# Identity products on TensorE, a split embedding, a later weight reload and a flat last sum in a four-layer vision tower

### What is the reference?

```python
patches = _patchify(x)                                   # (16, 36, 768)
h = concat(class_emb, patches @ W) + pos_emb             # (16, 37, 192)
# A linear attention, B attention with low-rank experts, C attention with normed q and k (softmax over columns),
# D attention and a three-branch MLP, E polynomial attention, F an int8 product, G attention:
h = h + block(layernorm(h))                              # block by block
# H, for every row with its two experts e and gates g:
y = sum(g[e] * (gelu(n @ W1[e] + b1[e]) @ W2[e] + b2[e]))  # n = layernorm(h), W1: 192x768, W2: 768x192
out = h + y
```

### What does the change do?

- 74 identity products are added at 13 places of TensorE's program, each ahead of a wait; in the gate of block H a bias product also comes behind the wait.
- The embedding becomes two phases, E (products and eviction) and P (transposes back), and the start of ORDER puts E of half 1 between P of half 0 and its next phase. ScalarE no longer waits for the parameters and constants before it evicts the embedding; the identity is loaded by a DMA of its own.
- The spare tiles' W1 is loaded again once four tiles' first products are done past the buffer's number (LAG), and not after one; W1's second part comes in rows of 384 values instead of three pieces of 128, with the banks of the hidden rows renumbered to fit.
- h is stored to DRAM and read back as 128 even rows of 888 values; the two addends are read in that shape, in two halves, by the queues of SyncE and ScalarE, and each half is added and stored by itself.

```diff
-IDLE_CUM, IDLE_SLOT, IDLE_ROWS = 9, 6, 12
-
-
-PHASES = ([("tok", "P")]
+LAG = 4
+HALVES = MT // 2
+IDLE_CUM, IDLE_SLOT, IDLE_ROWS = 9, 6, 15
+IDLE_DX, IDLE_AD, IDLE_S, IDLE_P, IDLE_Q, IDLE_Z, IDLE_BACK = (5, 3), 5, 8, 8, 5, 4, 10
+
+
+PHASES = ([("tok", "E"), ("tok", "P")]
...
-ORDER = ("01000010101101101010110010000101010101010010100110110111001010011011010101011001001010100110110110101001010100110110010111")
+ORDER = ("0010100010101101101010110010000101010101010010100110110111001010011011010101011001001010100110110110101001010100110110010111")
...
-        return [("tokT", c) for c in cs] + [("tok", c) for c in cs]
+        return [("tokT" if ph == "E" else "tok", c) for c in cs]
...
-        low_y, high_y = xn, xy[:, 0].rearrange("p a c d -> p (a c) d")[:, 0:BLOCKS]
+        flat = T * D // 128
+        spread = xy[:].rearrange("p a b c d -> p (a b c d)")
+        low_y, high_y, h_flat = (spread[:, flat * x:flat * x + flat] for x in range(3))
...
                 sp.dma_start(w1b[b], w1[e][:, 0]).then_inc(w1_loaded[b], 16)
                 for i in range(2):
                     r = slice(64 * i, 64 * i + 64)
-                    sp.dma_start(w1h[b][r].rearrange("p (x n) -> p x n", n=128),
-                                 w1[e][r, 1].rearrange("p (x i n) -> p i x n", i=2, n=128)[:, i]).then_inc(w1_loaded[b], 16)
+                    sp.dma_start(w1h[b][r], w1[e][r, 1, HID // 2 * i:HID // 2 * (i + 1)]).then_inc(w1_loaded[b], 16)
...
             for j in range(SPARE):
                 e = sp.value_load(tile_of[0:1, 0, j:j + 1], min_val=0, max_val=NE - 1)
                 b = j % WSETS
-                sp.wait_ge(fc1_done, MT * (j + 1))
+                sp.wait_ge(fc1_done, MT * (j + LAG))
+                sp.wait_ge(fc2_done, j + 1)
                 load_w1(e, b)
-                sp.wait_ge(fc2_done, j + 1)
                 load_w2(e, b)
 
-            sp.wait_ge(sent, 16 * TILES)
+            for c in range(PAIRS // 2):
+                sp.wait_ge(*evacuated(("eb", c)))
             for q in range(2):
                 for n, a, z in PIECES:
-                    sp.dma_start(oct_blocks(low_y, q, n)[a:z], oct_rows(rows_y[0:T], q, n)[a:z]).then_inc(low_back, 16)
-            for q in range(2):
-                sp.wait_ge(summed, 2 * q + 2)
-                for n, a, z in PIECES:
-                    sp.dma_start(oct_rows(out, q, n)[a:z], oct_blocks(h, q, n)[a:z]).then_inc(stored, 16)
-            sp.wait_ge(stored, 16 * 8)
+                    sp.dma_start(oct_rows(rows_h, q, n)[a:z], oct_blocks(h, q, n)[a:z]).then_inc(h_stored, 16)
+            sp.wait_ge(h_stored, 16 * 8)
+            sp.dma_start(h_flat, even(rows_h)).then_inc(h_back, 16)
+
+            sp.wait_ge(sent, 16 * TILES)
+            sp.dma_start(low_y[:, 0:HALF], even(rows_y[0:T])[:, 0:HALF]).then_inc(low_back[0], 16)
+            sp.dma_start(low_y[:, HALF:], even(rows_y[0:T])[:, HALF:]).then_inc(low_back[1], 16)
+            sp.wait_ge(summed, 1)
+            sp.dma_start(even(out)[:, 0:HALF], h_flat[:, 0:HALF]).then_inc(stored, 16)
+            sp.wait_ge(stored, 32)
...
-            act.dma_start(cst[:], consts).then_inc(loaded["consts"], 16)
+            act.dma_start(ident, consts[:, 0:128]).then_inc(loaded["ident"], 16)
+            act.dma_start(cst[:, 128:], consts[:, 128:]).then_inc(loaded["consts"], 16)
...
             act.wait_ge(zeroed, ZEROED)
-            act.wait_ge(loaded["params"], 16)
-            act.wait_ge(loaded["consts"], 16)
             for n, ph, q in SCHEDULE:
                 ps = range(P8 * q, P8 * q + P8)
                 kind = KIND.get(n)
-                if n == "tok":
+                if (n, ph) == ("A", "T") and q == 0:
+                    act.wait_ge(loaded["params"], 16)
+                    act.wait_ge(loaded["consts"], 16)
+                if (n, ph) == ("tok", "E"):
...
-                    sc.activation(hT[b][:, m], PS[2 * b + m % 2][:, TILE * (m // 2):TILE * (m // 2) + TILE], ACT.Gelu,
+                    sc.activation(hT[b][:, m], PS[2 * b + m // HALVES][:, TILE * (m % HALVES):TILE * (m % HALVES) + TILE], ACT.Gelu,
...
             act.wait_ge(sent, 16 * TILES)
-            for q in range(2):
-                for n, a, z in PIECES:
-                    act.dma_start(oct_blocks(high_y, q, n)[a:z], oct_rows(rows_y[T:2 * T], q, n)[a:z]).then_inc(high_back, 16)
+            act.dma_start(high_y[:, 0:HALF], even(rows_y[T:2 * T])[:, 0:HALF]).then_inc(high_back[0], 16)
+            act.dma_start(high_y[:, HALF:], even(rows_y[T:2 * T])[:, HALF:]).then_inc(high_back[1], 16)
+            act.wait_ge(summed, 2)
+            act.dma_start(even(out)[:, HALF:], h_flat[:, HALF:]).then_inc(stored, 16)
...
-            for c in range(PAIRS // 2):
-                dve.wait_ge(*evacuated(("eb", c)))
-            dve.wait_ge(low_back, 16 * 8)
-            dve.wait_ge(high_back, 16 * 8)
-            for c in range(PAIRS // 2):
-                x, y, z = part(low_y, c), part(high_y, c), part(h, c)
-                link(v.tensor_tensor(x, x, y, ALU.add))
-                v.tensor_tensor(z, z, x, ALU.add).then_inc(summed, 1)
+            dve.wait_ge(h_back, 16)
+            for x, half in ((0, slice(0, HALF)), (1, slice(HALF, flat))):
+                dve.wait_ge(low_back[x], 16)
+                link(v.tensor_tensor(h_flat[:, half], h_flat[:, half], low_y[:, half], ALU.add))
+                dve.wait_ge(high_back[x], 16)
+                v.tensor_tensor(h_flat[:, half], h_flat[:, half], high_y[:, half], ALU.add).then_inc(summed, 1)
...
-                    return PS[2 * (j % 2) + m % 2][:, TILE * (m // 2):TILE * (m // 2) + TILE]
+                    return PS[2 * (j % 2) + m // HALVES][:, TILE * (m % HALVES):TILE * (m % HALVES) + TILE]
 
                 for m in range(MT):
-                    mm(hidden(m), w1b[j % WSETS][:, 128 * m:128 * m + 128], xT[j % 2][:, 0], start=(m < 2), stop=False)
-                for m in range(MT):
-                    r = slice(64 * (m % 2), 64 * (m % 2) + 64)
-                    mm(hidden(m), w1h[j % WSETS][r, 128 * (m // 2):128 * (m // 2) + 128], xT[j % 2][r, 1],
-                       start=False, stop=(m >= MT - 2)).then_inc(fc1_done, 1)
+                    mm(hidden(m), w1b[j % WSETS][:, 128 * m:128 * m + 128], xT[j % 2][:, 0], start=(m % HALVES == 0), stop=False)
+                for x in range(HALVES):
+                    for i in range(2):
+                        r = slice(64 * i, 64 * i + 64)
+                        mm(hidden(x + HALVES * i), w1h[j % WSETS][r, 128 * x:128 * x + 128], xT[j % 2][r, 1],
+                           start=False, stop=(x == HALVES - 1)).then_inc(fc1_done, 1)
...
-                if n == "tok":
+                if (n, ph) == ("tok", "E"):
...
+                if (n, ph) == ("tok", "P"):
                     if q == 0:
-                        pe.wait_ge(loaded["consts"], 16)
+                        pe.wait_ge(loaded["ident"], 16)
...
                 if (n, ph) == ("A", "F"):
+                    if q == 0:
+                        keep_busy(("q", n, q, 0), 3)
+                        pe.wait_ge(loaded["consts"], 16)
                     wait_evacuated(("nT", n, q, 0), ("nT", n, q, 1))
...
                 if (n, ph) == ("A", "O"):
+                    if q == 1:
+                        keep_busy(("o", n, cs[0]), 4)
                     wait_evacuated(("q", n, q, 0), ("q", n, q, 1))
...
                 if ph == "Z":
+                    if (n, q) == ("G", 1):
+                        keep_busy(("oT", n, q, 0), IDLE_Z)
                     wait_evacuated(*[("o", n, c) for c in cs])
...
                 if (n, ph) == ("H", "G"):
+                    keep_busy(("gate", n, q), 3)
                     ps = start_job(("gate", n, q))
                     hg = prm("h_gate").rearrange("p (k e) -> p k e", k=3)
+                    wait_evacuated(("nT", n, q, 0), ("nT", n, q, 1))
                     mm(ps[0:GR, 0:OB * NE], ones[:, 0:GR], hg[0:1, 2].unsqueeze(1).broadcast_to([1, OB, NE]), start=True, stop=False)
-                    wait_evacuated(("nT", n, q, 0), ("nT", n, q, 1))
...
+                    keep_busy(("eb", cs[0]), 3)
...
+                    keep_busy(("dx", q), IDLE_DX[q])
                     wait_evacuated(("dT", q))
...
                 if ph == "F" and n != "A":
+                    if (n, q) == ("B", 1):
+                        keep_busy(("k", n, q, 0), IDLE_AD)
                     wait_evacuated(("nT", n, q, 0), ("nT", n, q, 1))
...
                 if ph == "S":
+                    if (n, q) == ("C", 0):
+                        keep_busy(("s", n, 0), IDLE_S)
                     wait_evacuated(*[(a, n, q, s) for s in range(2) for a in "kq"])
...
                 if (n, ph) == ("F", "P"):
                     if q == 0:
+                        keep_busy(("int", cs[0]), IDLE_Q)
                         pe.wait_ge(wconv, 1)
                     pe.wait_ge(*nq_ready.at((q, 1)))
...
 
+                    if (n, q) == ("G", 1):
```

(16 more changed lines are left out.)

### What did one profiled run look like?

How to read it: one execution, slowest core, us unless ns; L and a number is a source line. 1 busy time by engine, 2 the same in 40 slices (tenths; PEclk the granted TensorE clock), 3 DMA queues, 4 the chain that set the end, 5 groups by cost and what they waited for, 6 DMA issues and landing times.

```text
span 538.9 us, 9339 instructions
## 1 busy us (share of the span) xinstructions
PE 469.0 (87%) x3640; PEld 398.6 (74%) x3640; DVE 261.9 (49%) x718; ACT 174.2 (32%) x427; POOL 89.0 (17%) x154
## 2 busy tenths in 40 slices
PE   4679998898989898999999998899699867999970
PEld 4656676598867787878775878688689766999960
DVE  3137744554638537765362557567656611222212
ACT  0122223321143344444373431554221122233320
POOL 1030010001101110101100002410012376111220
PEclk9779959999989979999999999899967888999995
DMA  7920000000003000000000710043511035894003
GB/s 288 271 62 2 0 1 1 1 1 2 1 1 85 2 1 1 2 2 1 0 1 0 213 53 2 0 144 122 178 35 34 16 103 172 265 281 143 10 0 101
DMA packets 19431, 35.01 MB, mean 65 GB/s; under 512 B 2819, under 2 KB 12963, under 8 KB 19194
## 3 DMA queue, kind: packets, MB, share of 16 engines
q1 hardware_dynamic: 16906, 30.74, 19.2%
q0 software_dynamic: 1632, 2.59, 1.7%
q10 hardware_dynamic: 850, 1.09, 0.6%
HBM read 32.03 MB, written 3.13 MB: 65 GB/s over the span
## 4 chain that ended last, share of the span: by engine, by line
PE 76%; DVE 11%; issue 5%; ACT 3%; DMA 3%; SPq 1%; ACTq 1%; POOL 0%; POOLq 0%; DVEq 0%
PE bank L1418 10%; PE bank L1365 8%; PE bank L1455 7%; PE bank L1398 6%; PE bank L1624 6%; PE bank L1442 4%; PE bank L1711 4%; PE bank L1670 3%; PE bank L1445 3%; PE bank L1685 3%; PE bank L1657 2%; PE bank L1407 2%; PE bank L1470 2%; PE bank L1640 1%; PE bank L1379 1%
## 5 line engine op out<-in xcount | busy, mean ns | idle before, releaser
L558 POOL TENSOR_TENSOR rstd<-rstd_tmp,minus_half 111x3 f32<-111x3 f32 x20 | 17.2, 859 | 322.4 <-DVE rstd_tmp L880 322.4
L1418 PE MATMUL bank<-arena 96*111 96x192 f32 (+1 forms) x320 | 56.8, 327 | 0.0
L1365 PE MATMUL bank<-constants 128*128 128x128 f32 x380 | 54.8, 311 | 0.0
L1365 PEld LDWEIGHTS bank<-constants 128*128 128x128 f32 x380 | 53.2, 225 | 1.6 <-issue 1.0
L1418 PEld LDWEIGHTS bank<-arena 96*111 96x111 f32 (+1 forms) x320 | 52.1, 175 | 2.5 <-issue 2.3
L1398 PE MATMUL bank<-nT,arena 96*96 96x296 f32 (+1 forms) x144 | 42.5, 443 | 3.8 <-DVE nT L895 2.6
L1455 PE MATMUL bank<-arena,et 128*128 128x192 f32 x204 | 40.9, 355 | 3.0 <-ACT et L838 3.0
L1455 PEld LDWEIGHTS bank<-arena,et 128*128 128x128 f32 x204 | 35.9, 205 | 5.7 <-ACT et L838 3.8
L1624 PE MATMUL bank<-arena,qT 96*64 96x222 f32 (+1 forms) x320 | 37.0, 389 | 2.9 <-ACT qT L774 2.1
L1398 PEld LDWEIGHTS bank<-nT,arena 96*96 96x96 f32 (+1 forms) x144 | 24.5, 175 | 17.2 <-issue 7.3
L917 DVE TENSOR_TENSOR vblk<-bank,constants 111x384 f32<-111x384 f32 x40 | 21.8, 555 | 29.4 <-PE bank L1418 21.1
(11 more groups left out here) (261 smaller groups left out, 789.6 us busy)
## 6 DMA issues: line engine op xcount, KB each, us to landing
arena<-in_w SPq DMA_DIRECT2D x17, 576.0 KB, 4.5
arena<-in_w SPq DMA_DIRECT2D x17, 384.0 KB
arena<-in_w SPq DMA_DIRECT2D x34, 96.0 KB
arena<-in_patches SPq DMA_DIRECT2D x4, 606.0 KB, 8.1
arena<-in_c SPq DMA_DIRECT2D x2, 576.0 KB, 10.7
arena<-in_wpack SPq DMA_DIRECT2D x2, 576.0 KB
arena<-in_wpack SPq DMA_DIRECT2D x1, 1152.0 KB
arena<-in_wpack SPq DMA_DIRECT2D x1, 1008.0 KB
```

What stands on the lines that cost most here:

```text
L1365: mm(PS[b][:, 0:128], ident, ident, start=True, stop=True)
L1418: last = mm(o, nrep[q][k][0:96 + k, im], w(n + "_qkv", k, 2 * D, D), start=(k == 0), stop=(k == 1 and n != "B"))
```

### How long did it take before?

| what | us |
|---|---|
| median of 3 runs (lowest, highest) | 540.79 (540.55, 542.2) |
| the profiled execution, its own time | 540.65 |
| its span in the profile | 538.9 |
| TensorE busy in it | 469.0 (87%) |
| TensorE's weight loads | 398.6 (74%) |
| VectorE, ScalarE, GpSimd busy | 261.9, 174.2, 89.0 |
| mean granted clock of TensorE | 0.918 |

### What happened to the run time?

Run time went down by 5.5%.

The changed kernel takes 510.91 us (508.29 to 514.35 in 10 runs) against 540.67 us (538.86 to 547.05) of the kernel before beside it: a ratio of 0.945, 95% interval 0.942 to 0.948, or 29.8 us less. The profiled execution spans 507.0 us instead of 538.9, with a mean granted clock of 0.972 instead of 0.918. Runs of some of these kernels scatter with the granted clock: the ten of the changed kernel leave out one of 517.23 us, at a mean clock of 0.956, the times of the experiments are medians of all runs with lowest and highest beside them, and the ratios leave out runs like that one.

What follows compares the result with a forecast made beforehand. TensorE was taken to set the time nearly everywhere, by its products at the clock they are granted. Gains of 5, 3, 2, 6 and 4.5 us sum to 20.5, from 540.8 to about 520 us; 509 to 531 holds 8 times in 10.

Steps and rivals of the forecast that it cites:

- the start: Embedding: without ScalarE's parameter wait, transposes and half 1's products move under the transfers before the clock falls; 5 us.
- the hand-over to block B: 67 to 80 us, TensorE busy 12.34 of 13 us at clock 0.50; at 1.00 about 6 us; counted 3 us.
- the small holes of blocks C to H: Smaller waits of TensorE in blocks C to H, where identity products were added; counted 2 us.
- the expert tiles: TensorE idles while weight reloads share the DMA engines; reloads held back by four tiles free the first tiles: 6 us.
- the end: After ScalarE's seven serial loads and eight additions: two issues and four flat additions, half under the second load, save 4.5 us.
- The fear that 74 products would push real work aside: Rival: products don't fit their holes, clock falls elsewhere, reloads come too late; about 545 us; slower had 0.04.
- both waits of TensorE: Expert tiles: TensorE idle 3.4 us of 437 to 445 and 2.9 us of 451 to 456, at clock 0.79.

### Why was the prediction right, and which terms were off?

The prediction was 520 us in a range of 509 to 531, as a sum of five gains: 5 us at the start, 3 at the hand-over to block B, 2 in the small holes of blocks C to H, 6 in the expert tiles and 4.5 at the end. Measured were 510.9 us: inside the range and in the forecast direction, with 29.8 us gained instead of 20.8. That is 1.9 us from the lower end of the range, with the start, the holes and the end larger than forecast and the tiles smaller: the range held, but only just, and with its largest term off by a factor of three.

**The main cause is TensorE's granted clock, held up by the added identity products.** With these products alone the kernel before went from 539.9 to 523.7 us. With them cut from 128 columns to 16 in the changed kernel, every instruction and wait in place, it took 522.1 us (515.0 to 533.8), 11 us more. The mean granted clock says the same: 0.918 before, 0.957 with the products alone, 0.972 after. In the Trainium skill, TensorE: Matmul & The Clock Gate, section "What's actually happening", the throttled clock is the default and activity releases it. The traces agree that work holds the clock up: twelve products of block B's gate take 1.14 us in the changed kernel, at 1.00 (2.4 GHz), and 2.10 us once the 20 products added in blocks A and B are taken out, where stretches fall to the lower level (1.2 GHz; mean clock 0.59 from 50 to 62 us and 0.73 from 62 to 75). They agree for the default too where no work is left: in the last 17.0 us of the kernel before, without a product, the mean clock is 0.61.

- **The step that failed: block B and the small holes were put at 3 + 2 us; the identity products brought 16.** The mechanism was right, its size was not. I priced one low stretch (67 to 80 us) at half of what it could give back and treated the others as small, but from 390 to 420 us, in blocks G and H, the clock was 0.73, and from 180 to 210 us, behind block C's first products, 0.89. With the products alone 6.6 us came before block C, 5.0 in blocks C and D, 4.4 from there to the first tile. A better bound stood in the profile: a mean clock of 0.918 over 538.9 us is 44 us of missing clock, of which 7 were in the tail (17.0 us at 0.61), where TensorE has no work. It is a bound and not a price: with the products alone it fell by 22 us and the span by 16.9. After the whole change it is 0.028 x 507.0 = 14 us.
- **The fear that 74 products would push real work aside was unfounded in sum.** Only the five in block F look costly: from the MLP's first product to block F's first the kernel takes 80.0 us with the products alone, 79.0 before. TensorE's busy time fell from 469.0 to 461.7 us although 148 products came in (each of the 74 counts as two in the profile).
- **The start was put at 5 us; it gives 7 to 9.** With ScalarE's wait for the parameters put back alone, the changed kernel takes 519.9 us, 9 us more. The main reasoning (eviction under the transfers, half 1's products before the clock falls) held: block A's first products moved from 35.39 to 26.97 us. Two steps of it did not. Half 1's 48 products were to need about half of their 8.36 us at full clock and need 6.09: the clock was back at 1.00 from 28 us on, so that only part of them had run at half. And the layernorm of half 0 does not wait for the parameters in the changed kernel: they are issued at 11.6 us and land 7.3 us later, while ScalarE begins it at 23.5 us, right behind half 1's eviction. What I left out is that block A's first products ran at half clock before, 4.23 us for the eight that now take 2.02.
- **How the gains at the start and from the products add up stays open.** The products alone save 16.0 us up to the first tile, both together 23.0, so the start adds 7.0 there. Alone it saved 5.3 in the one execution that was profiled, and 9 us by the median of four runs that lie between 521.8 and 534.6 us. Without the 20 products in blocks A and B the changed kernel is 11.1 us late at block C in its profiled execution, where the start had added 10.0; its four runs took 512.0 to 524.7 us.
- **The tiles were put at 6 us; they gave 3.3.** Holding the reload back works: put back to one tile's lag, it makes the tiles 3.7 us longer (90.1 for 86.4 us). But I had charged both waits of TensorE to the reload, and the first, ahead of the first tile's second product, stayed: busy 1.81 of 4.80 us in the changed kernel, 1.66 of 4.80 with the reload put back. It doesn't come from the reload, which in the changed kernel begins behind the fourth tile's first products, when this wait is over: ScalarE's six activations make 1.7 us of it, and for 1.8 us TensorE waits for nothing that the profile shows.
- **The end was put at 4.5 us; it gave 5.6** (17.4 to 11.8 us from the last product's start to the end), by one issue in the chain instead of seven and four additions instead of eight, as argued; this was read from the traces, not run alone.

### What carries over to other kernels?

When a kernel is bound by TensorE, price its holes by the clock that they cost and not by their own length: one minus the mean granted clock, times the span, bounds what the clock can give back and can be read from the profile; it was 44 us here, where I had counted on 5. Fill a hole, at the places where the clock falls, with products that give TensorE real work: issuing them was not enough here, as the same 74 cut to 16 columns left the kernel 11 us slower. An early gain lasted in these traces only where the clock held in the stage that then moved forward, and bulk reloads belong behind the first tiles that they would slow.

### What did the runs show of the hardware that was not expected?

The granted clock makes the same program scatter. With the added products cut to 16 columns the four runs lie between 515.0 and 533.8 us, without those of blocks A and B between 512.0 and 524.7, and the kernel before took 529.6 us once, at a clock of 0.940, and 537.2 to 547.1 otherwise. With all 74 products the kernel before stays within 521.4 to 523.8 us in four runs and the changed one within 508.3 to 517.2 in twelve. The Trainium skill, TensorE: Matmul & The Clock Gate, section "What's actually happening", calls the change of clock run-variable, with the same kernel meeting it at different points; the scatter of these runs fits that. So the kernels with all the products also spread less, in these few runs.

The profile's clock does not show the start. It has 1.00 from the first microsecond on, but of the embedding's products the kernel before runs 14 from 9 to 12 us, as many as from 24 to 27 us at 0.50, and 23 from 13 to 16 us, nearly the 24 from 28 to 31 us at 1.00. The changed kernel runs 14 from 8 to 11 us and 25 from 11 to 14 us.

TensorE can also wait for nothing that the profile shows: 2.6 us in pieces of up to 0.7 us in the fourth tile while weights are reloaded, and 1.5 us there with the reload held back. What it waits for there stays open.
